# A fused perceiver block on one core: sums of squares taken part by part over all four chunks

### What does this kernel compute?

```python
def _layernorm(x, axis=-1, eps=1e-05):
    m = jnp.mean(x, axis=axis, keepdims=True)
    v = jnp.var(x, axis=axis, keepdims=True)
    return (x - m) / jnp.sqrt(v + eps)
...
x = x + _L0_xattn_ref(_layernorm(x), ctx_768, ...)
x = x + _L0_attn_ref(_layernorm(x), ...)
x = x + _L0_ffn_ref(_layernorm(x), ...)
```

### What does the change do?

The loop over the chunks moves into `mean_of`, inside the loop over the parts: part 0 of chunks 0 to 3, then part 1 of chunks 0 to 3, and so on. Norms and `rms2` wait once, for the squares of all chunks.

```diff
-        def mean_of(squares, c, kind, bank):
+        def mean_of(squares, kind, bank):
 
             n = stat_rows(kind)
             for k in range(SUBS[kind]):
-                mm = PE.matmul(ps[32 * c:32 * c + 32, bank, 0:n], w(kind + "mean")[:, k * 32:(k + 1) * 32],
-                               squares[:, c * CH + k * n:c * CH + (k + 1) * n],
-                               start=(k == 0), stop=(k == SUBS[kind] - 1))
+                for c in range(NC):
+                    mm = PE.matmul(ps[32 * c:32 * c + 32, bank, 0:n], w(kind + "mean")[:, k * 32:(k + 1) * 32],
+                                   squares[:, c * CH + k * n:c * CH + (k + 1) * n],
+                                   start=(k == 0), stop=(k == SUBS[kind] - 1))
             return mm
...
-            for c in range(NC):
-                pe.wait_ge(s["norm_squared"], base(tag) + c + 1)
-                mm = mean_of(square, c, kind, 4)
-            mm.then_inc(s["norm_var"], 1)
+            pe.wait_ge(s["norm_squared"], base(tag) + NC)
+            mean_of(square, kind, 4).then_inc(s["norm_var"], 1)
...
-            for c in range(NC):
-                pe.wait_ge(s["rms_squared"], c + 1)
-                mm = mean_of(slot(1), c, "", 0)
-            mm.then_inc(s["rms_mean"], 1)
+            pe.wait_ge(s["rms_squared"], NC)
+            mean_of(slot(1), "", 0).then_inc(s["rms_mean"], 1)
...
-            for c in range(NC):
-                mm = mean_of(alphas, c, "", 0)
-            mm.then_inc(s["single_ps"], 1)
+            mean_of(alphas, "", 0).then_inc(s["single_ps"], 1)
```

### Where does the old version spend its time?

One profiled execution on the slowest core, in us unless ns is written; L12 is line 12 of the kernel. 1 busy time (PEld: TensorE's weight loads), 2 busy tenths in 40 slices (PEclk: granted clock), 3 DMA queues, 4 the chain that ended last, 5 costly groups with the idle time before them and its releaser, 6 DMA issues.

```text
span 969.2 us, 29763 instructions
## 1 busy us (share of the span) xinstructions
PE 857.2 (88%) x12430; PEld 594.4 (61%) x12430; DVE 487.6 (50%) x788; ACT 514.4 (53%) x571; POOL 91.9 (9%) x70
## 2 busy tenths in 40 slices
PE   6559999999999999999999999969675679976977
PEld 4345776777777777777777777746221245456366
DVE  4504445345345345345445445228499754354564
ACT  1136776777777777777777777833400041241622
POOL 2000000000000000000000000000055520000000
PEclk9669999999999999999999999989888799997989
DMA  7698677886887786786786786400200000000001
GB/s 201 111 270 199 160 171 155 179 178 153 176 178 156 173 182 155 173 182 156 172 182 156 171 185 154 103 3 1 65 0 1 1 1 0 1 1 0 1 1 44
DMA packets 88692, 110.29 MB, mean 114 GB/s; under 512 B 10192, under 2 KB 83920, under 8 KB 88272
## 3 DMA queue, kind: packets, MB, share of 16 engines
q1 hardware_dynamic: 88528, 108.73, 49.6%
q10 hardware_dynamic: 128, 1.05, 0.9%
HBM read 79.83 MB, written 28.33 MB: 112 GB/s over the span
## 4 chain that ended last, share of the span: by engine, by line
PE 72%; DVE 14%; DMA 6%; issue 3%; SPq 3%; ACT 1%; DVEq 0%; ACTq 0%
PE PS L428 20%; PE PS L460 11%; PE PS L341 11%; PE PS L348 10%; DVE arena L1182 4%; PE PS L233 3%; DMA k_turn<-arena 3%; DVE arena L1174 3%; PE PS L403 3%; PE PS L640 2%; DMA arena<-ctx_t 2%; SPq L379 2%; PE PS L241 2%; PE PS L220 2%; PE PS L880 1%
## 5 line engine op out<-in xcount | busy, mean ns | idle before, releaser
L497 ACT ACTIVATE arena<-PS 128x1024 f32<-128x1024 f32 (+1 forms) x416 | 402.5, 1021 | 174.4 <-PE PS L460 173.8
L428 PE MATMUL PS<-arena 128*32 128x128 f32 x6656 | 226.4, 276 | 0.0
L428 PEld LDWEIGHTS PS<-arena 128*32 128x32 f32 x6656 | 170.3, 109 | 63.1 <-ACT arena L497 44.6
L395 DVE COPY arena<-PS 128x512 f32<-128x512 f32 (+1 forms) x128 | 74.1, 589 | 210.0 <-PE PS L348 210.0
L460 PE MATMUL PS<-arena 64*128 64x128 f16 (+1 forms) x3328 | 135.6, 219 | 21.1 <-issue 18.5
L460 PEld LDWEIGHTS PS<-arena 64*128 64x128 f16 (+1 forms) x3328 | 97.9, 97 | 64.0 <-issue 49.5
L357 DVE TENSOR_SCALAR arena<-PS,WA 128x512 f16<-128x512 f32 (+1 forms) x128 | 81.0, 633 | 100.7 <-PE PS L341 100.7
L341 PE MATMUL PS<-arena,WA 96*128 96x512 f32 (+1 forms) x256 | 119.2, 571 | 10.8 <-DMA arena<-ctx_t 10.2
L348 PE MATMUL PS<-WA,arena 96*128 96x128 f32 (+1 forms) x832 | 123.4, 291 | 1.6 <-DVE QT L1107 1.6
L348 PEld LDWEIGHTS PS<-WA,arena 96*128 96x128 f32 (+1 forms) x832 | 100.6, 190 | 14.0 <-DVE QT L1107 2.5
L409 POOL TENSOR_TENSOR arena<-arena,WA 128x512 f16<-128x512 f32 x32 | 33.3, 1043 | 571.8 <-PE PS L428 519.7
(11 more groups left out here) (182 smaller groups left out, 696.6 us busy)
## 6 DMA issues: line engine op xcount, KB each, us to landing
arena<-k_turn SPq DMA_DIRECT2D x256, 128.0 KB, 3.5
arena<-ctx_t SPq DMA_DIRECT2D x32, 600.4 KB, 5.5
arena<-k_turn SPq DMA_DIRECT2D x128, 144.2 KB, 4.0
k_turn<-arena SPq DMA_DIRECT2D x128, 128.0 KB, 3.0
k_turn<-arena SPq DMA_DIRECT2D x64, 144.2 KB, 2.9
WB<-w_b SPq DMA_DIRECT2D x1, 4106.5 KB, 27.4
arena<-arena SPq DMA_DIRECT2D x12, 128.0 KB, 2.4
X<-x_t SPq DMA_DIRECT2D x1, 1024.0 KB, 7.2
```

Of the source, the lines that this page charges most:

```text
L395: return V.tensor_copy(v_sb[u][0:rows, 4 * g:4 * g + n, :, 0:16], ps[0:rows, bank, 0:n * P].rearrange("p (n h m) -> p n h m", n=n, h=PAIRS))
L428: mm = PE.matmul(ps[32 * c:32 * c + 32, 4 + u, r * P:(r + 1) * P], v_sb[u][0:rows, i, h, :], p_sb[buf][0:rows, h * P:(h + 1) * P], start=( ...
L497: A.activation(p_sb[P_RING[NB * u + i]][0:rows, :].rearrange("p (a n) -> p a n", a=2), ps[0:rows, 2 * par:2 * par + 2, :], ACT.Exp).then_i ...
```

### How long did it take before?

| | before |
|---|---|
| time, median of 3 (us) | 971.94 (971.88 to 975.69) |
| time of the profiled execution (us) | 971.03 |
| its span (us) | 969.2 |
| PE busy (us, share of the span) | 857.2 (88%) |
| ACT busy | 514.4 (53%) |
| DVE busy | 487.6 (50%) |
| mean granted TensorE clock, share of full speed | 0.944 |
| records of line 220 (sums of squares) | 192 of 128 columns, 16 of 256 |

### What did the forecast say?

TensorE was taken to bound the stretches where the change acts, in the chain of waits. 971.94 - 1.4 (sums over alpha) - 0.5 (six other places) = 970.0 us; with none or one clock fall likeliest, predicted 970.6, range 968.5 to 976.5.

### Did it help?

Change in run time: +0.31%.

| | before | after |
|---|---|---|
| median of 20 runs each (us) | 974.33 (970.68 to 978.65) | 977.45 (972.37 to 981.82) |
| ratio after / before, 95% interval | | 1.0031 [1.0015, 1.0046] |
| profiled execution, its time (us) | 971.03 | 975.09 |
| its span (us) | 969.2 | 973.3 |

The changed kernel is slower by 0.31%, about 3.0 us of 974.33. The 971.94 us ahead of the prediction were three of these runs. In the new kernel L221 is the sums of squares, L234 the spreading back, L242 the centring, L260 the squaring.

The account below looks back on a forecast made before the run.

Parts of the forecast that it names:

- the sums over alpha: Sums over alpha, on the chain of waits: they wait for nothing new, 2.40 us become about 1.0, gaining 1.4 us.
- six other places: Five norms and rms2: the sums must await the last squares, so 0 to 0.25 us gained each, say 0.5 together.
- The new order's rate: Seven places: 32 records alternating over four column groups take 0.84 us as in the attention, not 2.52; up to 1.6 gained.
- The wait for the last squares: Norms and rms2: in norm2 the last square ends at 658.89, so sums end at 659.7 to 660.0, before 660.01.
- The price of a fall: Spreading back: 5.42 us in the per-head norm against 3.84 in norm3, so a fallen clock costs about 1.6 us.
- How many falls: New idle time, some 1.4 us ahead of the sums: none or one clock fall likeliest, each costing about 1.6 us.
- a rival with a fall in four more norms and a longer one in two places: New idle time lowers the clock: six times 1.6, less 1.9, gives 979.6 us; chance of slower by over 0.5%: 0.18.

### Why was the prediction wrong?

- **Main cause.** The kernel became 0.31% slower (ratio 1.0031 [1.0015, 1.0046]; 974.33 to 977.45 us) because TensorE's granted clock fell from 1.00 to 0.50 ahead of the spreading back in two norms that had kept it, and fell earlier in rms2: the spreading back went from 3.84 to 5.42 us, 3.85 to 5.48 and 5.46 to 6.04, 3.8 us in all. In the two norms TensorE now has 1.4 us of idle time, 1.1 us of sums and 1.4 us of idle time ahead of the spreading back; before it had 2.5 us of sums right behind the centring, and one idle stretch. With three matmuls added at each of the six waits ahead of the sums, whose results nobody reads, the two norms were back at 3.84 and 3.85 us and the time at 0.9993 [0.9979, 1.0007] of before.
- **What was forecast.** 970.6 us, range 968.5 to 976.5, a little faster: 1.4 us from the sums over alpha (measured in the trace: 1.34), up to 0.25 us from each of the six other places, and none or one fall of the clock. The kernel before was then known by three runs at 971.94 us; by 20 runs it is 974.33. That accounts for 2.4 of the 6.9 us between 970.6 and the measured 977.45 us, which lies 0.95 us above the range, but not for the direction: forecast -1.3 us, measured +3.
- **The new order's rate: right.** I took it that neighbouring matmuls for four different column groups overlap, so that a place takes about 1 us. 32 records took 1.12 us, against 2.5, with nothing changed but their order and the wait ahead of them; with the sums over alpha alone in the new order, those took 1.05 us in place of 2.40. The Trainium skill, "TensorE: Matmul & The Clock Gate", "Why this matters for your kernels", advises to put outputs of at most 32 rows at PSUM partitions 32j so that each lands in a distinct column group; the outputs lay so before as well. The order of issue made the rest, 2.2 times, in these rows.
- **The wait for the last squares: right, its gain too high.** The norms and rms2 can't start until the last chunk is copied and squared, so the gain is used up there. In norm2 the sums end 2.55 us after the centring, before 2.52. I gave these six places 0 to 0.25 us each; it was none.
- **The price of a fall: right here.** 1.6 us was forecast, 1.58 and 1.63 were measured. It is no constant: with the changed kernel's sums over alpha put back to the old order, the clock stayed down for all of norms' spreading back, 6.79 us, 2.9 more than before.
- **How many falls: wrong, the step that failed.** I thought none or one likeliest; the sum of 970.0 counted none, and the forecast of 970.6 added 0.6 us, less than half of one, although a rival with a fall in four more norms and a longer one in two places, 979.6 us, stood beside it. norm1 and norms fell, rms2 fell earlier, norm2 and norm3 did not. I looked only at the idle time and not at how little work was left between. The runs show that it took both, the new idle time and the shorter sums: with the single wait alone, in the old order, 1.4 us of idle time, 2.5 us of sums and 1.4 us of idle time left the clock up in both norms, in two profiled kernels; 1.4, 1.1 and 1.4 us let it fall in both, in two others. Over norm1, norm2, norm3 and norms it fell in 4 of the 8 places of those last two kernels, and in none of the 24 of the other six. The gain of the new order was itself half of the cause: TensorE had the same work in less of its time.
- **Where the 2.5 us come from.** 3.8 us of slower spreading back less 1.34 us over alpha, near the 3.0 measured. With alpha put back to the old order the loss was larger, ratio 1.006 [1.0035, 1.0086], as it should be: by 2.8 us, of which 1.34 are the sums over alpha and 1.3 the longer fall in norms.
- **What stays open.** Why norm1 and norms fell and norm2 and norm3 did not, with the same stretches between centring and spreading back, no run here tells. So two idle stretches with 1.1 us of matmuls between them make a fall possible and don't settle it, and the moment at which they come may count as well. In norm1 that moment was the same in both kernels that fell (sums from 18.01 and 18.00 us), and the other four with the single wait came later (18.84 to 20.21); in norms the two that fell differed (949.71 and 953.82 us). So in norm1 the traces don't separate the moment from the idle time. The times, each over 8 to 20 runs, speak against the moment alone: 1.0031 and 1.006 of before for the two kernels with short sums between idle stretches, 0.9993 and 0.997 for the two that fill one of these.

### What carries over to other kernels?

Where matmuls with 32-row outputs wait for nothing else, issue neighbours to different column groups; it more than halved their time here. Where they end right after the last input arrives, find what the last input leaves of the gain first: here nothing. And a burst of matmuls between two waits can also be what keeps the clock up, as 2.5 us did here and 1.1 us did in only half of the norms: if it gets shorter or starts later, add up what remains between the idle stretches, and if that is little, put other useful matmuls into one of them, here best in the one behind the sums, which in rms2 is the longer.

### What did the runs show of the hardware?

- Matmuls that nobody needs made the kernel faster. The changed kernel stood at 1.0031 of the kernel before; with three matmuls of 256 columns behind the sums, where TensorE waits for root and reciprocal, it stood at 0.997 [0.9953, 0.9987]. In rms2, where it otherwise idles for 4 us, the spreading back took 3.84 us with them, 5.46 before.
- The clock can fall or hold at one place with nothing changed near it: the spreading back of the per-head norm took 5.42 us in six of eight profiled kernels and 3.73 us in two, one of which had no change near it.
- Different column groups need not alternate at every matmul. In the per-head norm, runs of two matmuls of 256 columns to a group took 1.17 us; strictly alternating they took 1.11.
- A VectorE step (add a constant, 128 columns) that takes 0.23 us in norm2 took 2.65 us in rms2, where GpSimd was working, and ended 0.1 us after GpSimd's memset; started 1.4 us later against the same memset, it took 1.28 us and again ended 0.1 us after it. So the sums of rms2 have slack: a delay there of the length tried costs nothing. The Trainium skill, "Advanced Engine Details and Errata", "VectorE Performance Modes", says that VectorE's second SBUF port is shared with GpSimd, and that GpSimd instructions and VectorE instructions in a two-port mode block each other; the rows fit that, but no run here took the memset away or shows the mode of the step.
